# A graph attention layer: eight segments of blocks, first nodes on ScalarE's queue, one transfer of row constants, hinted last branches

### What does this kernel compute?

```python
H = X @ W_fc + b_fc
s_src = H @ w_att[:d]
s_dst = H @ w_att[d:]
scores = s_src[:, None] + s_dst[None, :] + b_att
scores = jnp.where(A > 0, scores, jnp.float32(NEG_INF))
alpha = jax.nn.softmax(scores, axis=1)
return alpha @ H          # ref(X, A)
...
x = _layernorm(x + ref(x, adj), axis=-1)
```

### What does the change do?

The blocks are grouped 1, 1, 2, 2, 2, 2, 3, 3 instead of 1, 1, 2, 3, 3, 3, 3, with new places for the spreading of the maximum, and nodes of a segment are loaded later in the segment before. The first nodes are issued by ScalarE instead of SyncE. W, the bias and b_att are one array and one transfer, after chunk 15 instead of chunk 10. The first maximum is finished before the first masks are made, with 24 more warm-up matmuls. The fold of the nodes' sum comes one chunk earlier, ahead of the guards; its matmul stays before chunk 27. ScalarE normalises its tiles after all transposed sums are copied. The general path's branch on each engine is hinted, with its hint location at the start of the program.

```diff
-SEG_BLOCKS = (1, 1, 2, 3, 3, 3, 3)
+SEG_BLOCKS = (1, 1, 2, 2, 2, 2, 3, 3)
 SEGS = len(SEG_BLOCKS)
...
-WARM_UP, WARM_ON = 23, 24
...
-SOURCE_SLOT, BIAS_SLOT, SUM_SLOT, GUARD_SLOT, FOLD_SLOT = 6, 14, 9, 25, 26
-ROW_LOADS_AFTER = 10
+WARM_UP, WARM_ON, WARM_LAST = 23, 24, 24
+SOURCE_SLOT, BIAS_SLOT, SUM_SLOT, FOLD_SLOT, GUARD_SLOT = 6, 19, 9, 25, 27
+ROW_LOADS_AFTER = 15
...
 def score_slot(q):
     s = segment_of(q)
     first, slots = AT[(SEG_START[s - 1], 0)], 2 * SEG_BLOCKS[s - 1]
-    return first + min(q - SEG_START[s], max(0, slots - 3))
+    return first + max(0, slots - 3 - (s == SEGS - 1) - (SEG_START[s + 1] - 1 - q))
...
-SPREAD_AT = (None, 1, 3, 6, 11, 17, 24)
-SPREAD_BANK = (0, 0, 1, 4, 2, 3, 5)
+SPREAD_AT = (None, 1, 3, 6, 10, 14, 18, 23)
+SPREAD_BANK = (0, 0, 1, 4, 5, 6, 7, 2)
 SPREADS = {n: s for s, n in enumerate(SPREAD_AT) if s}
-TOTAL_BANKS = (6, 7)
+TOTAL_PIECES = ((6, 0, SIDE - E1), (7, SIDE - E1, 2 * (SIDE - E1)), (5, 2 * (SIDE - E1), D))
 SCORED_IN = {n: [q for q in range(1, NB) if score_slot(q) == n] for n in range(NCH)}
 TOP_STARTS = {top_slot(s): s for s in range(1, SEGS)}
...
-        Wsb = sb("Wsb", [P, KD, D])
+        row_consts = sb("row_consts", [P, KD * D + D + 1])
...
-        bx = sb("bx", [P, D])
-        batt = sb("batt", [P, 1])
...
+        Wsb = row_consts[:, 0:KD * D].rearrange("p (k d) -> p k d", k=KD)
+        bx, batt = row_consts[:, KD * D:KD * D + D], row_consts[:, KD * D + D:KD * D + D + 1]
...
+        @contextmanager
+        def general_path(engine, ahead, name):
+            again = engine.value_load(flag[0:1, 0:1], min_val=0, max_val=1)
+            engine.br_cond(again == 0, name, block.end_bb).branch_hint(ahead)
+            with nc.body(name, valid_engines=[engine.engine]):
+                yield
+                engine.br(block.end_bb)
...
         def _(sp):
+            ahead = sp.mark_branch_hint_location()
...
             for k, (c0, c1) in enumerate(((0, WT_COLS[1]), (WT_COLS[1], WT_COLS[2]))):
                 sp.dma_start(att_WT[:, c0:c1], WT[:, c0:c1]).then_inc(wt_in[k], 16)
-            load_nodes(0)
             for n, (b, h) in enumerate(CHUNKS):
                 if n:
                     for q in SCORED_IN[n]:
@@ -323,17 +335,14 @@
                 else:
                     sp.dma_start(raw[:, n % RAW, :], adjT[b, h]).then_inc(raw_in[n % RAW], 16)
                 if n == ROW_LOADS_AFTER:
-                    sp.dma_start(Wsb[:, :, :], W.rearrange("p (k d) -> p k d", k=KD)).then_inc(w_in, 16)
-                    sp.dma_start(bx[:, :], b_fc.to_broadcast([P, D])).then_inc(b_in, 16)
-                    sp.dma_start(batt[:, :], b_att.to_broadcast([P, 1])).then_inc(b_in, 16)
+                    sp.dma_start(row_consts[:, :], W_b).then_inc(consts_in, 16)
             store(sp, fast, 0, IT, stored)
             store(sp, fast, IT, RT - 2, stored)
...
             sp.wait_ge(flag_set, 1)
-            again = sp.value_load(flag[0:1, 0:1], min_val=0, max_val=1)
             sp.wait_ge(stored, 16 * 4)
-            with sp.If(again == 0):
+            with general_path(sp, ahead, "general_sp"):
...
+            act.dma_start(x_all[:, 0:JT, :], x_nodes[0].rearrange("p (t d) -> p t d", t=JT)).then_inc(x_in[0], 16)
             act.wait_ge(const_set, CONSTANTS)
             nc.scalar.activation(warm[:, :], step_bias[:, :], ACT.Exp)
             exponentials()
@@ -432,11 +446,10 @@
                         transposed(act, fast, r)
             for r in range(2, RT):
                 transposed(act, fast, r)
-                if on_act(r - 2):
-                    normalise_act(act, fast, r - 2)
-            normalise_act(act, fast, RT - 2)
+            for r in range(IT, RT - 1):
...
-                for k, r in enumerate(TOTAL_BANKS):
-                    nc.vector.tensor_scalar(prior[:, k * P:(k + 1) * P], side(r), TINY, None, ALU.mult).then_inc(prior_set, 1)
+                for r, c0, c1 in TOTAL_PIECES:
+                    nc.vector.tensor_scalar(prior[:, c0:c1], bank(r)[:, E1:E1 + c1 - c0], TINY, None, ALU.mult).then_inc(prior_set, 1)
...
-                dve.wait_ge(w_in, 16)
-                nc.vector.tensor_reduce(guard[:, G_W:G_W + 1], Wsb[:, :, :].rearrange("p k d -> p (k d)"), AX.X,
+                dve.wait_ge(consts_in, 16)
...
             start_top(0)
+            finish_top(0)
             for t in range(JT):
-                if t == 1:
-                    finish_top(0)
                 dve.wait_ge(raw0_in[t // 2], 16)
                 at = slice(t * HW, (t + 1) * HW)
...
-                    dve.wait_ge(b_in, 32)
+                    dve.wait_ge(consts_in, 16)
...
                 if n == FOLD_SLOT:
                     fold()
-                if n == FOLD_SLOT + 1:
+                if n == FOLD_SLOT + 2:
                     keep_prior()
...
                 pe.wait_ge(fold_set, 1)
-                for k, r in enumerate(TOTAL_BANKS):
-                    last = nc.tensor.matmul(side(r), ones[:, :], xsum[:, 0, k * P:(k + 1) * P], start=False, stop=True, skip_group_check=True)
+                pe.wait_ge(rescaled[1], IT * (SEGS - 1))
+                for r, c0, c1 in TOTAL_PIECES:
+                    last = nc.tensor.matmul(bank(r)[:, E1:E1 + c1 - c0], ones[:, :], xsum[:, 0, c0:c1], start=False, stop=True, skip_group_check=True)
                 last.then_inc(prior_mm, 1)
...
                     last.then_inc(wvec_mm, 1)
             warm_up(WARM_ON)
             broadcast_top(0)
+            warm_up(WARM_LAST)
             pe.wait_ge(top_set, 1)
             first_products()
             for n in range(1, NCH):
                 if n in SPREADS:
                     broadcast_top(SPREADS[n])
-                if n == FOLD_SLOT + 1:
+                if n == FOLD_SLOT + 2:
                     total_nodes()
...
-        "W": np.ascontiguousarray(W.reshape(KD, P, D).transpose(1, 0, 2)).reshape(P, KD * D),
-        "b_fc": b_fc.reshape(1, D),
-        "b_att": np.asarray(inputs["L0_gnn_b_att"]).reshape(1, 1),
+        "W_b": np.ascontiguousarray(np.concatenate(
+            [W.reshape(KD, P, D).transpose(1, 0, 2).reshape(P, KD * D), np.repeat(b_fc.reshape(1, D), P, axis=0),
+             np.repeat(np.asarray(inputs["L0_gnn_b_att"]).reshape(1, 1), P, axis=0)], axis=1)),
```

More of the change, by code:

```diff
@@ L1 @@
-from contextlib import ExitStack
+from contextlib import ExitStack, contextmanager
 from math import e as EULER, log
@@ L75, in score_slot, with build @@
     first, slots = AT[(SEG_START[s - 1], 0)], 2 * SEG_BLOCKS[s - 1]
-    return first + min(q - SEG_START[s], max(0, slots - 3))
+    return first + max(0, slots - 3 - (s == SEGS - 1) - (SEG_START[s + 1] - 1 - q))
 def top_slot(s):
     return score_slot(SEG_START[s + 1] - 1)
-SPREAD_AT = (None, 1, 3, 6, 11, 17, 24)
-SPREAD_BANK = (0, 0, 1, 4, 2, 3, 5)
+SPREAD_AT = (None, 1, 3, 6, 10, 14, 18, 23)
+SPREAD_BANK = (0, 0, 1, 4, 5, 6, 7, 2)
 SPREADS = {n: s for s, n in enumerate(SPREAD_AT) if s}
-TOTAL_BANKS = (6, 7)
+TOTAL_PIECES = ((6, 0, SIDE - E1), (7, SIDE - E1, 2 * (SIDE - E1)), (5, 2 * (SIDE - E1), D))
 SCORED_IN = {n: [q for q in range(1, NB) if score_slot(q) == n] for n in range(NCH)}
 TOP_STARTS = {top_slot(s): s for s in range(1, SEGS)}
-def build(nc, x_nodes, adjT, WT, W, b_fc, b_att, out):
+def build(nc, x_nodes, adjT, WT, W_b, out):
     with ExitStack() as ctx:
@@ L150, in build @@
         banks = ctx.enter_context(nc.psum_tensor("banks", [P, 8, 512], F32))
+        Wsb = row_consts[:, 0:KD * D].rearrange("p (k d) -> p k d", k=KD)
+        bx, batt = row_consts[:, KD * D:KD * D + D], row_consts[:, KD * D + D:KD * D + D + 1]
         wt_in = [sem("wt_in0"), sem("wt_in1")]
-        w_in, b_in = sem("w_in"), sem("b_in")
+        consts_in = sem("consts_in")
         raw0_in = [sem("raw0_in0"), sem("raw0_in1")]
@@ L347, in _ @@
         def _(pool):
+            ahead = pool.mark_branch_hint_location()
             nc.gpsimd.memset(ones[:, :], 1.0).then_inc(const_set, 1)
@@ L375, in _ @@
             pool.wait_ge(flag_set, 1)
-            with pool.If(pool.value_load(flag[0:1, 0:1], min_val=0, max_val=1) == 0):
+            with general_path(pool, ahead, "general_pool"):
                 for h in range(HALVES):
@@ L386, in _ @@
         def _(act):
+            ahead = act.mark_branch_hint_location()
             def exponentials():
@@ L434, in _ @@
                 transposed(act, fast, r)
-                if on_act(r - 2):
-                    normalise_act(act, fast, r - 2)
-            normalise_act(act, fast, RT - 2)
+            for r in range(IT, RT - 1):
+                normalise_act(act, fast, r)
             act.wait_ge(flag_set, 1)
-            with act.If(act.value_load(flag[0:1, 0:1], min_val=0, max_val=1) == 0):
+            with general_path(act, ahead, "general_act"):
                 for n in range(HALVES * NB):
@@ L454, in _ @@
         def _(dve):
+            ahead = dve.mark_branch_hint_location()
             def scores(q):
@@ L551, in guard_parts @@
```

(27 more changed lines are left out.)

### Where does the old version spend its time?

How to read it: one execution, slowest core, us unless ns; L and a number is a source line. 1 busy time by engine, 2 the same in 40 slices (tenths; PEclk the granted TensorE clock), 3 DMA queues, 4 the chain that set the end, 5 groups by cost and what they waited for, 6 DMA issues and landing times.

```text
span 166.2 us, 3184 instructions; the slowest of 8 cores (162.6 to 166.2 us)
## 1 busy us (share of the span) xinstructions
PE 138.6 (83%) x1147; PEld 116.3 (70%) x1147; DVE 112.9 (68%) x394; ACT 109.1 (66%) x165; POOL 31.0 (19%) x57
## 2 busy tenths in 40 slices
PE   7918959687399993999999999969999799999820
PEld 6805848476288882788878888748887688887610
DVE  2259495923839595648999979898779713474840
ACT  3016498759867943995987977859989994601320
POOL 2000301400080005200000870000550000141440
PEclk9995999999999999699999999999999999999975
DMA  4899999999999999999999999999999930001121
GB/s 72 196 337 338 325 342 332 345 327 313 331 348 337 255 214 343 339 336 320 358 357 342 339 340 320 281 318 351 339 339 361 377 122 0 2 4 65 63 96 40
DMA packets 8372, 43.90 MB, mean 264 GB/s; under 512 B 1056, under 2 KB 1696, under 8 KB 4384
## 3 DMA queue, kind: packets, MB, share of 16 engines
q1 hardware_dynamic: 8352, 43.65, 80.0%
HBM read 42.60 MB, written 1.05 MB: 263 GB/s over the span
## 4 chain that ended last, share of the span: by engine, by line
DMA 56%; PE 24%; ACT 7%; DVE 4%; issue 3%; SPq 2%; POOL 1%; ACTq 0%
DMA raw<-in_adjT 56%; PE banks L734 19%; ACT mask L416 5%; PE banks L239 3%; PE banks L224 1%; DVE G L505 1%; ACT G L399 1%; SPq L303 1%; POOL rstd L269 1%; ACT banks L407 1%; DVE y L249 1%; DVE stats L254 1%; SPq L320 1%; SPq L307 0%; PE banks L727 0%
## 5 line engine op out<-in xcount | busy, mean ns | idle before, releaser
L734 PE MATMUL banks<-G,mask 128*128 128x257 f16 x1024 | 120.7, 277 | 13.5 <-ACT mask L416 10.0
L734 PEld LDWEIGHTS banks<-G,mask 128*128 128x128 f16 x1024 | 100.5, 99 | 31.4 <-issue 10.0
L416 ACT ACTIVATE mask<-raw,step_bias 128x1024 f16<-128x1024 int32 x62 | 67.5, 1140 | 17.1 <-DMA raw<-in_adjT 16.9
L505 DVE SCALAR_TENSOR_TENSOR G<-x_all,e,G 128x256 f16<-128x256 f32 x64 | 26.8, 481 | 12.3 <-ACT G L399 12.2
L399 ACT ACTIVATE G<-x_all,e 128x256 f16<-128x256 f32 x64 | 27.1, 497 | 6.1 <-POOL e L369 4.1
L364 POOL TENSOR_TENSOR rescale<-euler,top_drop 128x1 f32<-128x1 f32 x6 | 4.6, 769 | 98.4 <-DVE top_drop L489 98.4
L466 DVE CUSTOM_DVE_ANT_0 junk_dve<-x_all,wd 128x256 bf16<-128x256 f32 x60 | 21.7, 420 | 0.0
L369 POOL TENSOR_TENSOR e<-euler,above 128x4 f32<-128x4 f32 x15 | 18.1, 1221 | 0.0
L532 DVE TENSOR_TENSOR xsum<-xsum,x_all 128x1024 f32<-128x1024 f32 x14 | 17.1, 1219 | 0.0
L513 DVE TENSOR_SCALAR banks<-banks,rescale 128x257 f32<-128x257 f32 x24 | 10.0, 485 | 9.6 <-PE banks L734 8.5
L231 ACT ACTIVATE ZT<-banks 128x256 f32<-128x256 f32 x8 | 3.0, 379 | 12.3 <-PE banks L224 12.3
(11 more groups left out here) (65 smaller groups left out, 67.6 us busy)
## 6 DMA issues: line engine op xcount, KB each, us to landing
raw<-in_adjT SPq DMA_DIRECT2D x31, 1024.0 KB, 18.1
x_all<-in_x_nodes SPq DMA_DIRECT2D x16, 512.0 KB, 20.1
raw<-in_adjT SPq DMA_DIRECT2D x2, 512.0 KB, 9.1
out<-y SPq DMA_DIRECT2D x1, 512.0 KB, 2.6
Wsb<-in_W SPq DMA_DIRECT2D x1, 256.0 KB, 18.3
out<-y SPq DMA_DIRECT2D x1, 256.0 KB, 2.5
out<-y SPq DMA_DIRECT2D x2, 128.0 KB, 1.9
att_WT<-in_WT SPq DMA_DIRECT2D x1, 130.5 KB, 2.6
```

The costliest lines, as they stand in the source:

```text
L416: nc.scalar.activation(mask[:, n % MSK, at], raw[:, n % RAW, at], ACT.Sigmoid, bias=step_bias[:, 0:1], scale=200.0).then_inc(mask_set, 1)
L505: nc.vector.scalar_tensor_tensor(out=g[:, t, 1, 0:D], in0=x_all[:, j, :], scalar=e[:, j:j + 1], in1=g[:, t, 0, 0:D], op0=ALU.mult, op1=ALU ...
L734: return nc.tensor.matmul(bank(h * IT + i)[:, 0:E1], mask[:, n % MSK, at:at + P], g_slot(b)[:, t, part, 0:E1], start=(b == 0 and t == 0 an ...
```

### How fast was the old version?

| what | value |
|---|---|
| time, median of 3 | 168.89 us (168.72 to 169.99) |
| the profiled execution's own time | 168.33 us |
| its span, slowest core (core 0) | 166.2 us (cores: 162.6 to 166.2) |
| busy, core 0: PE, DVE, ACT, POOL | 138.6, 112.9, 109.1, 31.0 us |
| DMA moved | 43.90 MB in 8372 packets, 1056 of them under 512 B |
| chain of waits, largest shares | DMA of raw edges 56%, PE matmuls of the products 19% |
| one rescale of a tile (128x257): DVE, ACT | 485 ns, 443 ns |
| stores of 128 KB (the last two), median from issue to landing | 1.9 us |

### What happened to the run time?

Change in run time: -3.0%.

The changed kernel took 164.07 us (median of 4 runs, 163.09 to 164.52), the kernel before 168.81 us beside it: 0.970 of the time, 95% interval 0.9635 to 0.9764. The profiled execution took 163.97 us with a span of 162.2 us on core 4. The spans of the cores, which ran from 162.6 to 166.2 us, now run from 160.9 to 162.2. The times in this document are medians of all executions, while a ratio and its interval leave out those that fell in a slower state of the chip, so a ratio can differ a little from that of the two medians beside it.

A forecast was written before the change was run, and what follows sets the result against it. The prediction took edge transfers to bound the kernel up to about 109 us and TensorE after that. 168.9 - 1.3 - 0.3 - 1.3 - 0.5 - 1.0 + 0.2 = 164.7 us, rounded up to 165.0, range 163.0 to 168.0.

The forecast's parts named there:

- The frame: Whole kernel: paced by the transfer of the edges up to about 109 us and by TensorE after that.
- The row constants: Edge stream, 50 to 60 us: one transfer with long rows gives back most of 2.1 us lost to short packets, -1.3 us.
- The start: First loads: the first nodes' issue leaves SyncE, which frees 0.42 us ahead of the first edges, -0.3 us.
- The fold: TensorE at 129.72 us: its 1.33 us wait for the fold of the nodes' sum is removed, -1.3 us.
- The last tiles: ScalarE at 156.96 us: the last transposed sum is copied ahead of a normalisation of 0.60 us, -0.5 us.
- The exit: After the flag at 161.17 us: some 3 us are branch and exit, hinted branches may take a third, -1.0 us.
- The marks at the start: Start of the program: the hint locations placed there may cost 0.2 us.
- The eighth segment and the later node loads: Edge stream: neither shortens it, and the added rescaling lies where TensorE waits for edges anyway, 0 us.

### Why was the prediction right?

The forecast was 165.0 us in a range of 163.0 to 168.0; the time was 164.07, 3.0% below the kernel before (interval 2.4 to 3.6%). The largest part is the stream of edges: between the slowest cores of the two profiles 2.3 of 4.0 us were gained before chunk 22 (chunks are counted from 0), the last one at which the chain of waits rests on a transfer of edges. In the kernel before, the DMA engines of four cores moved only 228 to 264 GB/s in the 10 us in which the row constants came in, and those cores began the mask of chunk 22 at 107.6 to 108.9 us, the others at 105.1 to 106.4; in the new kernel all begin it by 106.7 us. With the constants as three transfers again the new kernel took 167.37 us, 1.4% of the old kernel's time more, and all eight cores fell to 259 to 280 GB/s in that stage.

No single part carries the result, though. Put into the old kernel alone, one transfer of the row constants gave 0.65%, and the fold of the nodes' sum ahead of the guards 0.6% or less (0.2% between the medians). Taking the hints off the branches cost the new kernel 0.6%, which is not clear of noise in the time but clear in the trace. ScalarE's new order at the end, which was not run alone, goes with 0.35 us in the trace. These make 3 to 3.5 us of the 4.7. The rest could not be given to one part: undoing one transfer or the fold's order in the new kernel cost 1.4% each, more than either brought alone. The cores lie closer together in the new kernel (1.6 us from the first to the last in the mean of its four executions, 3.0 to 3.3 us in those of the kernel before), which counts where the slowest core is the time. Not run by themselves were the move of the constants from chunk 10 to chunk 15, the first nodes on ScalarE's queue and the earlier first maximum with its 24 more warm-up matmuls.

**The frame: edges until 109 us, TensorE after that.** It held. TensorE began chunk 22 2.3 us earlier on the slowest core, as soon as its edges and mask were there, and then worked with 0.6 us of waits in the stretch to 140 us.

**The row constants, -1.3 us.** One transfer instead of three was to give back most of 2.1 us. The size was right for that part alone, 1.1 us in the old kernel, but that is partly luck, as the reason given was wrong and the whole stream gained 2.3 us on the slowest core and 0.55 us on the median core. The dip from 336 to 264 GB/s was put down to short packets. With the bias row written 128 times into memory, so that packets had the same 1 KB and only the source addresses differed, a packet took 47 to 66 ns on every core; read from one place it had taken 331, 295, 211 and 204 ns on the four cores whose edges came latest, and 44 to 85 ns on the others. That run gained as much (0.7%) as the single transfer. So reading one row 128 times made the packets slow where they were slow, not their length of 1 KB. Nor are slow packets all of the dip: on core 5 of the old kernel the DMA engines were busy for only 0.23 of the time from 57 to 59 us and moved 34 GB/s:

```profile
57.00:59.00 2.00, 2.00 (x20) 1.74 (x19) 0.28 (x4) 2.00 (x4) 0.00 (x0) 1.00 0.23 34
```

Why single cores were late is settled only in part, since some still were with repeated rows (106.1 to 109.4 us for the start of chunk 22's mask). The Trainium skill, "DMA: Bandwidth & Descriptors", section "Specifications", puts the smallest transfer for full rate at 512 B; that agrees with the 1 KB packets not being slow by their size (47 to 66 ns), and would not have supported my reason. The 4-byte pieces of b_att lie below that threshold; their part was not measured by itself, and the 4-byte packets of the record took 9 to 10 ns in the mean, with three transfers and with one.

**The start, -0.3 us.** Issuing the first nodes on ScalarE's queue was to let SyncE begin the edges earlier. It can't be told from noise: the fifth load of edges lands at 25.90 us instead of 26.16 on the median core. The first products even start 1.3 us later (14.26 against 12.97 us): the weights now land behind the first nodes, and 24 more warm-up matmuls stand ahead; which of the two it is was not run. As forecast, this costs nothing while the edges set the pace.

**The fold, -1.3 us.** TensorE waited 1.33 us for VectorE to fold the nodes' sum, and this was to reach the end in full. This term was too large. The wait vanished, but only 0.9 us of it reached the last product on the median core, and 0.6 us between the slowest cores; the rest went into new waits of TensorE, for the small columns of G (0.31 us) and for masks. Alone in the old kernel the order gave 1.0 us in the trace of the median core. What the prediction did not see is that the change itself loads VectorE there: the bias additions moved from chunks 14 to 21 to chunks 19 to 26, since the constants come later. With the fold behind the guards again the new kernel took 166.40 us, 1.4% more: TensorE waited 1.8 us for the fold, and on two cores, the slowest among them, its granted clock then fell to 0.50 for 3.4 us, which cost 1.6 us (10.71 instead of 9.07 us for the same 80 products). So the old order costs more in the new kernel than it did in the old one. That the moved bias additions are why is argued from the list of VectorE's work (2.5 us of them between chunk 22 and the fold's end, 0.4 us before), not run.

**The last tiles, -0.5 us.** Copying the last transposed sum ahead of a normalisation of 0.60 us was to give most of it. Measured 0.35 us: ScalarE copies the last transposed sum ahead of its normalisations, but then VectorE's chain of additions and statistics for the tiles before is what the last tile waits for.

**The exit, -1.0 us.** The stretch from the flag to the end went from 5.2 to 3.9 us on the median core; without the hints it was 5.3 again. The prediction spoke of branch and exit in general; it is TensorE's branch. It took 3.69 us before, 3.59 us in the new kernel without a hint and 0.40 us with one (on the slowest cores), and the other engines wait for it at the end. The other engines' branches took under 0.1 us either way. The Trainium skill, "Advanced Engine Details and Errata", section "Control Flow Timing", gives about 108 ns for a compare-and-branch; the other engines' 0.04 to 0.08 us lie somewhat below that, TensorE's 3.69 us far above it, and here the measurement decides. Part of the gain is hidden now: with the branch short, the landing of the last store, and SyncE's reading of the flag that the change put behind it (0.46 us), set the end. The marks at the start, put at 0.2 us, delayed SyncE's first issue by 0.1 us (0.83 instead of 0.73 us).

**The eighth segment and the later node loads, 0.** They were put at nothing, and this held within what the runs can tell. The new kernel with seven segments and the old node loads took 0.9708 of the kernel before, against 0.970. They are not what made it faster; a few tenths of a us in either direction stay open.

The terms came to -4.2 us, the measured difference is -4.7, and that they lie so close is in part luck, as errors offset each other. Between the slowest cores the stage up to chunk 22 gave 2.3 us where the constants and the start were put at 1.6, the products gave 0.6 where the fold was put at 1.3, the last tiles 0.35 instead of 0.5, and the exit 0.75, about the 0.8 that hints and marks were put at. That is the 4.0 us between the spans. The rest is in no term, and about 0.4 us of it lies outside the spans in the two profiled executions. The time was 1.8 to 1.9 us longer than the slowest core's span in the new kernel and the four made from it, and 2.3 to 2.8 us in the kernel before and the three made from it (each the mean of a kernel's executions). Neither the hints nor the single transfer made this, since it is 1.8 us without hints and 2.8 us with one transfer in the old kernel; what did is open.

### What carries over to other kernels?

When a stream is the bound, look at its GB/s stage by stage, on every core: a dip at the same busy share marks transfers that occupy the engines without moving bytes, one at a lower share marks idle engines, and here a row read by all partitions was cheaper as 128 copies in memory (0.7%). Find out which engine the others meet last at the end of a program: a single unhinted branch can cost microseconds there. An engine with slack on average can be the bound for a few chunks, so when work is moved, look at what it now stands in front of. When an edit lengthens a wait of TensorE, look at the granted clock behind it on every core before the whole loss is put down to the wait.

### What was not expected of the hardware?

- The same 1 KB packets took 44 to 331 ns in the mean from one core to another when 128 of them read one row, and 47 to 66 ns when they read 128 rows. While they were in flight on core 0, the bytes moved fell below 80 GB/s for about 1 us, with all 16 DMA engines busy.
- Around the small transfers engines also stood idle: on core 2 of the kernel before only 8 to 10 of 16 were busy for 2 us, on core 5 only about 2 from 57.5 to 59 us, and with repeated rows the same is seen on core 6 (8 to 11 of 16 for 1.5 us). With the three in one transfer at least 14 were busy on every core in the same stretch.
- TensorE's conditional branch took 3.5 to 4.3 us unhinted and 0.40 us hinted, over the eight cores.
- After the same wait of 1.8 us TensorE's granted clock fell to half for 3.4 us on two cores and stayed at 1.00 on the other six (the new kernel with the fold behind the guards).
- Small transfers on one queue came late beside a large one on another: with the first nodes (512 KB) issued by ScalarE at 0.80 us, the first weights (130.5 KB) issued by SyncE at 0.83 us landed 0.2 us behind the nodes on every core, and VectorE could use them at 6.37 us (core 4) instead of 3.43 us (core 0 before, where SyncE issued the nodes behind them). No run changed this alone. The line of the timeline after:

```profile
6.37 0.88 DVE L603 TENSOR_SCALAR wcol<-ones,att_WT 128x128 f32<-128x128 f32 x4 [5.37 <-DMA att_WT<-in_WT]
```
